# A transformer decoder on one core: stages begin per unit, sums go by block, and VectorE makes the low halves of V's weight at a change of layer

## The diff under test

- `norm_pass` takes statistics of its own only in passes 1 and 2. Those of pass 3 are taken per unit in cross attention, one turn after the unit's update.
- Cross attention and the layers wait for the pass before the norm pass (`pass_done`), and GpSimd's staging of each unit waits for the normalising of that unit (`ln_step`).
- GpSimd zeroes the two tiles of spread probabilities ahead of norm pass 2 instead of after norm pass 3.
- The first W_low is made in six chunks instead of one instruction.
- At a change of layer chunks 4 and 5 of W_low are made by VectorE instead of GpSimd, with a semaphore of their own.
- The sum with y and the store of the result go in four pieces (units 0 to 19, then four units each), as the last blocks are done.

```diff
@@ -512,7 +514,9 @@
             def next_weights(l, g):
 
                 if g == 2:
-                    sp.wait_ge(attnw_split, l * QKV_CHUNKS + QKV_CHUNKS)
+                    sp.wait_ge(attnw_split, l * 4 + 4)
+                    hold(sp)
+                    sp.wait_ge(attnw_split_v, l * 2 + 2)
                     hold(sp)
                 a = (g - 2) * BANK
                 sp.dma_start(W[:, a:a + BANK], attn_w[bass.ds(l + 1, 1), :, a:a + BANK].rearrange("o p n -> p (o n)"))\
@@ -528,9 +532,11 @@
             sp.wait_ge(probs_zero, 1)
             all_layers(sp, turns, next_weights)
 
-            sp.wait_ge(pass_done, PASSES_BEFORE_LAYERS + 1)
-            sp.dma_start(out.rearrange("b t d -> t b d"), XA[:, :].rearrange("t (b d) -> t b d", d=D)).then_inc(out_sem, 16)
-            sp.wait_ge(out_sem, 16)
+            for i, (a, b) in enumerate(((0, 5 * FB), (5 * FB, 6 * FB), (6 * FB, 7 * FB), (7 * FB, UNITS))):
+                sp.wait_ge(summed, i + 1)
+                sp.dma_start(out[a:b].rearrange("b t d -> t b d"), XA[:, a * D:b * D].rearrange("t (b d) -> t b d", d=D))\
+                  .then_inc(out_sem, 16)
+            sp.wait_ge(out_sem, 4 * 16)
 
 
         @block.gpsimd
@@ -598,6 +604,7 @@
 
                 def stage(w):
                     n, u = w.n, w.u
+                    pool.wait_ge(ln_step, u + (3 * UNITS + 1))
                     pool.wait_ge(C.xT_ps.sem, C.xT_ps.before(n, 1))
                     hold(pool)
                     pool.tensor_copy(xa[:, 0:D], cols(XB, u * D, D))
@@ -625,6 +632,8 @@
                 def stage(w):
                     n, u = w.n, w.u
                     pool.wait_ge(C.xT_ps.sem, C.xT_ps.before(n, 1))
+                    if w.kind == "entry":
+                        pool.wait_ge(ln_step, u + (5 * UNITS + 1))
                     if w.behind is not None:
                         pool.wait_ge(CF.upd.sem, CF.upd.of(w.behind, 1))
                     hold(pool)
@@ -746,12 +755,10 @@
                     t.unit(newton, 0)
                     t.unit(stage, 2)
                     t.unit(unit_length, 0, 1)
-                    t.refill(split_low, 4)
                     t.unit(bias, -1, 0)
                     t.unit(unit_length, 0, 2)
                     t.unit(rotate_sum, 1, 0)
                     t.unit(rotate_sum, 1, 1)
-                    t.refill(split_low, 5)
                     t.unit(bias, -1, 1)
                     t.unit(rotate_sum, 1, 2)
                     t.unit(unit_length, 0, 3)
@@ -775,16 +782,18 @@
 
             norm_pass(1)
             self_attention(1)
-            norm_pass(2)
-            cross_attention(3)
-            norm_pass(3)
-
-            pool.wait_ge(pass_done, PASSES_BEFORE_LAYERS)
+            pool.wait_ge(pass_done, 2)
             pool.memset(PTF[0], 0.0)
             pool.memset(PTF[1], 0.0).then_inc(probs_zero, 1)
+            norm_pass(2)
+            cross_attention(2)
+            norm_pass(3)
+
             pool.wait_ge(attnw_high, QKV_CHUNKS)
-            pool.tensor_tensor(W_low[:, :], W[:, 0:QKV], W_high[:, :].bitcast(FP32), ALU.subtract)\
-                .then_inc(attnw_split, QKV_CHUNKS)
+            for c in range(QKV_CHUNKS):
+                a = slice(c * BANK, (c + 1) * BANK)
+                pool.tensor_tensor(W_low[:, a], W[:, a], W_high[:, a].bitcast(FP32), ALU.subtract)\
+                    .then_inc(attnw_split if c < 4 else attnw_split_v, 1)
             pool.wait_ge(ffnw_high, 1)
             pool.tensor_tensor(WF_low[:, :], F1[:, :], WF_high[:, :].bitcast(FP32), ALU.subtract).then_inc(ffnw_split, 1)
             layers()
@@ -1126,7 +1135,7 @@
             act.wait_ge(ffnw_in, 16)
             act.activation(WF_high[:, :], F1[:, :], ACT.Copy).then_inc(ffnw_high, 1)
             act.wait_ge(down_in, 16 * LAYERS)
-            act.wait_ge(pass_done, PASSES_BEFORE_LAYERS)
+            act.wait_ge(pass_done, PASSES_BEFORE_LAYERS - 1)
             layers()
 
 
@@ -1155,7 +1164,7 @@
                     for o in range(UNITS // NU):
                         dve.wait_ge(x_in[o], 16)
                         unit_stats(o)
-                else:
+                elif k == 2:
                     with dve.Fori(0, UNITS // NU) as o:
                         unit_stats(o)
 
@@ -1281,8 +1290,14 @@
                     dve.wait_ge(C.y_ps.sem, C.y_ps.of(n, 1))
                     dve.tensor_tensor(cols(XA, u * D, D), cols(XA, u * D, D), YCROSS, ALU.add).then_inc(C.updated.sem, 1)
 
+                def statistics(w):
+                    n, u = w.n, w.u
+                    dve.wait_ge(C.updated.sem, C.updated.of(n, 1))
+                    dve.bn_stats(cols(stats, u * 6, 6), cols(XA, u * D, D)).then_inc(ln_step, 1)
+
                 def turn_cross(t):
                     t.run(store_o, 3, 0)
+                    t.run(statistics, 4)
                     t.run(store_pT, 2, 0)
                     t.run(recip, 2, 2)
                     t.run(store_o, 3, 1)
@@ -1426,6 +1441,23 @@
                     m = w.n
                     dve.wait_ge(CF.down_ps.sem, CF.down_ps.of(m, 1))
                     dve.tensor_tensor(block_of(w), block_of(w), PTP[:, :], ALU.add).then_inc(CF.upd.sem, 1)
+
+                def add_input(w):
+
+                    if w.kind != "drain":
+                        return
+                    m, a = w.n, (w.u if w.u > 4 else 0) * (FB * D)
+                    b = (w.u + 1) * (FB * D)
+                    dve.wait_ge(CF.upd.sem, CF.upd.of(m, 1))
+                    dve.tensor_tensor(XA[:, a:b], XA[:, a:b], XB[:, a:b], ALU.add).then_inc(summed, 1)
+
+                def split_low(l, c):
+
+                    dve.wait_ge(attnw_high, l * QKV_CHUNKS + (c + 1))
+                    hold(dve)
+                    a = slice(c * BANK, (c + 1) * BANK)
+                    dve.tensor_tensor(W_low[:, a], W[:, a], W_high[:, a].bitcast(FP32), ALU.subtract)\
+                        .then_inc(attnw_split_v, 1)
 
                 def turns(t):
                     t.unit(flip, -4)
@@ -1459,9 +1491,11 @@
                     t.unit(rotate, 0, 3)
                     t.unit(norm2, 0, 1)
                     t.unit(flip, -2)
+                    t.refill(split_low, 4)
                     t.unit(clamp, 0)
                     t.unit(evac_low, 1)
                     t.unit(rowmax, -1, 0)
+                    t.refill(split_low, 5)
                     t.unit(rowmax, -1, 1)
                     t.unit(below, -1, 0)
                     t.unit(rotate, 1, 0)
@@ -1499,6 +1533,7 @@
                     t.unit(clamp, 2)
                     t.unit(evac_low, 3)
                     t.unit(rowmax, 1, 0)
+                    t.block(add_input, -4)
 
                 all_layers(dve, turns)
 
@@ -1509,8 +1544,6 @@
             norm_pass(3, XA, XB)
             dve.wait_ge(down_in, 16 * LAYERS)
             layers()
-            dve.wait_ge(CF.upd.sem, CF.upd.of(LAYERS * NFB - 1, 1))
-            dve.tensor_tensor(XA[:, :], XA[:, :], XB[:, :], ALU.add).then_inc(pass_done, 1)
 
 
         @block.tensor
@@ -1762,7 +1795,7 @@
                 def project(w, c, *freed):
                     n, p = w.n, w.p
                     if w.opens:
-                        pe.wait_ge(attnw_split, w.layer * QKV_CHUNKS + (c + 1))
+                        pe.wait_ge(attnw_split, w.layer * 4 + (c + 1))
                     for f in freed:
                         if f:
                             pe.wait_ge(f.sem, f.value)
@@ -1780,7 +1813,7 @@
                 def project_v(w, c, *freed):
                     n, p = w.n, w.p
                     if w.opens:
-                        pe.wait_ge(attnw_split, w.layer * QKV_CHUNKS + (c + 5))
+                        pe.wait_ge(attnw_split_v, w.layer * 2 + (c + 1))
                     for f in freed:
                         if f:
                             pe.wait_ge(f.sem, f.value)
@@ -1979,9 +2012,9 @@
             pe.wait_ge(selfw_in, 32)
             self_attention(1)
             pe.wait_ge(attnw_in, 16)
-            cross_attention(3)
+            cross_attention(2)
             pe.wait_ge(down_in, 16 * LAYERS)
-            pe.wait_ge(pass_done, PASSES_BEFORE_LAYERS)
+            pe.wait_ge(pass_done, PASSES_BEFORE_LAYERS - 1)
             layers()
 
 
```

More of the change, by code:

```diff
@@ L192, in build @@
         out_sem = sem("out_sem")
+        summed = sem("summed")
         const_made = sem("const_made")
@@ L204, in build @@
         attnw_split = sem("attnw_split")
+        attnw_split_v = sem("attnw_split_v")
         ffnw_split = sem("ffnw_split")
```

## The program it belongs to

```python
x = x + attn(layernorm(x), Wq, Wk, Wv, Wo, bo)        # causal, 16 heads of 8
x = x + xattn(layernorm(x), ctx, Wq, Wk, Wv, Wo)      # 16 heads of 64 over ctx_1024
y = layernorm(x)
for i in range(6):                                     # local attention, window 32, 16 heads of 64
    y = attn_layer(shift_tokens(y), Wqkv[i], q_scale[i], k_scale[i], Wo[i]) + y
    y = ffn_layer(shift_tokens(y), ln_g[i], ln_b[i], W1[i], b1[i], W2[i], b2[i]) + y
x = x + y
# attn_layer: q, k of unit length per head, times a scale, rotary; softmax in a window; times v; times Wo
# ffn_layer: layernorm, W1 (128 -> 2*341), a * gelu(gate), W2 (341 -> 128)
```

## The kernel as it stood

| | before |
|---|---|
| time, median of 3 | 3843.95 us (3843.27 to 3847.53) |
| the profiled execution's own time | 3851.72 us |
| its span | 3849.9 us |
| granted TensorE clock, mean | 0.977 |
| busy: TensorE matmul / VectorE / ScalarE / GpSimd | 93% / 82% / 71% / 71% |
| norm pass 2, from the last update of self attention to the first matmul of cross attention | 366.9 to 388.1 us |
| norm pass 3, from the last update of cross attention to the first matmul of the layers | 853.8 to 887.2 us |
| the last matmul ends; the last sum starts; the span ends | 3835.6; 3836.3; 3849.9 us |

### One profiled run, no edit

One profiled execution on the slowest core, in us unless ns is written; L12 is line 12 of the kernel. 1 busy time (PEld: TensorE's weight loads), 2 busy tenths in 40 slices (PEclk: granted clock), 3 DMA queues, 4 the chain that ended last, 5 costly groups with the idle time before them and its releaser, 6 DMA issues.

```text
span 3849.9 us, 142351 instructions
## 1 busy us (share of the span) xinstructions
PE 3576.6 (93%) x52352; PEld 2869.6 (75%) x52352; DVE 3148.8 (82%) x4969; ACT 2731.4 (71%) x6586; POOL 2726.1 (71%) x3418
## 2 busy tenths in 40 slices
PE   5997999986999999999999999999999999999996
PEld 3775788864678777777777777778777777777875
DVE  6887454557999989998899988999889988899993
ACT  3664666655777777777777777777777777777773
POOL 3554233327888888887888878888788887888871
PEclk9998999997999999999999999999999999999997
DMA  2000000000111111111111111111111111111111
GB/s 96 0 0 4 1 0 0 0 22 16 43 42 44 43 40 44 42 44 44 40 44 42 44 44 40 44 41 44 44 40 44 42 44 43 41 39 36 42 34 43
DMA packets 132976, 134.76 MB, mean 35 GB/s; under 512 B 72481, under 2 KB 83234, under 8 KB 132130
## 3 DMA queue, kind: packets, MB, share of 16 engines
q1 hardware_dynamic: 132386, 126.85, 13.5%
HBM read 24.05 MB, written 2.10 MB: 7 GB/s over the span
## 4 chain that ended last, share of the span: by engine, by line
PE 66%; issue 9%; DVE 9%; POOL 6%; SPq 5%; DMA 2%; ACT 1%; DVEq 1%; POOLq 0%; ACTq 0%
PE bank L1526 7%; PE bank L1846 7%; PE bank L1806 6%; PE bank L1528 6%; PE bank L1527 6%; PE bank L1830 5%; PE bank L1857 5%; PE bank L1677 3%; SPq L480 3%; POOL rsb L641 2%; DVE tu L1321 2%; DMA V<-PTs 2%; PE bank L1691 2%; PE bank L1714 2%; PE bank L1724 2%
## 5 line engine op out<-in xcount | busy, mean ns | idle before, releaser
L641 POOL TENSOR_TENSOR rsb<-tu 128x512 f32<-128x512 f32 x768 | 994.6, 1301 | 138.4 <-DVE tu L1321 73.2
L1321 DVE TENSOR_TENSOR tu<-bank,tabs 128x1024 f32<-128x1024 f32 x768 | 918.3, 1215 | 79.9 <-ACT sq L944 38.8
L672 POOL TENSOR_TENSOR rsb<-rsb,rn 128x512 f32<-128x512 f32 x576 | 599.2, 1044 | 7.1
L981 ACT ACTIVATE P<-bank,nb,rn 128x64 f32<-128x64 f32 x1536 | 489.4, 429 | 111.3 <-POOL nb L663 55.6
L1526 PE MATMUL bank<-W_high,yTh 128*128 128x512 f32 x1152 | 524.2, 455 | 33.9 <-issue 15.5
L1806 PE MATMUL bank<-ident,rsb 128*128 128x128 f32 x3072 | 454.4, 278 | 30.7 <-POOL rsb L672 25.6
L679 POOL TENSOR_TENSOR P<-P,ri 128x1024 f32<-128x1024 f32 x192 | 368.1, 1917 | 140.1 <-DVE ri L1364 139.7
L1528 PE MATMUL bank<-W_high,yTl 128*128 128x512 f32 x1152 | 460.2, 399 | 0.0
L1527 PE MATMUL bank<-W_low,yTh 128*128 128x512 f32 x1152 | 459.9, 399 | 0.0
L1806 PEld LDWEIGHTS bank<-ident,rsb 128*128 128x128 f32 x3072 | 349.8, 141 | 110.4 <-issue 39.4
L1857 PE MATMUL bank<-W,OT 128*128 128x128 f32 x3072 | 378.4, 277 | 2.1 <-ACT OT L996 2.1
(11 more groups left out here) (162 smaller groups left out, 8314.4 us busy)
## 6 DMA issues: line engine op xcount, KB each, us to landing
QP<-PTs SPq DMA_DIRECT2D x672, 64.0 KB, 2.0
V<-PTs SPq DMA_DIRECT2D x672, 64.0 KB, 2.0
W<-attn_w_dram SPq DMA_DIRECT2D x30, 256.0 KB, 2.9
xs<-XB SPq DMA_DIRECT2D x48, 128.0 KB
xs<-XB SPq DMA_DIRECT2D x48, 127.0 KB
W<-attn_w_dram SPq DMA_DIRECT2D x5, 512.0 KB, 4.1
XA<-x_dram SPq DMA_DIRECT2D x4, 512.0 KB, 6.0
W<-cross_w_dram SPq DMA_DIRECT2D x1, 2048.0 KB, 10.3
```

The costliest lines, as they stand in the source:

```text
L641: pool.tensor_tensor(r, t[:, 0], t[:, 1, :, ::-1, :], ALU.add).then_inc(C.rsum.sem, 1)
L672: pool.tensor_tensor(r, r, rn[:, k:k + 8].unsqueeze(2).to_broadcast([T, 8, DH]), ALU.mult).then_inc(C.normed.sem, 1)
L981: e = act.activation(pv[:, h], SPS[r][:, c * 2 * WIN:(c + 1) * 2 * WIN].rearrange("t (b k) -> t b k", b=2), ACT.Exp, bias=nb[:, r * 8 + c: ...
L1321: dve.tensor_tensor(t, ps, tb, ALU.mult).then_inc(C.rotated.sem, 1)
```

## Timing with the edit

Run time went down by 0.85%.

| | before | after |
|---|---|---|
| time, median | 3843.61 us (3839.47 to 3847.53, 4 runs) | 3809.77 us (3802.31 to 3819.46, 4 runs) |
| ratio, after to before | | 0.9915, 95% interval 0.9893 to 0.9938 |
| profiled execution, own time and span | 3851.72, 3849.9 us | 3819.46, 3817.7 us |
| mean granted TensorE clock | 0.977 | 0.984 |
| last update of self attention starts; first matmul of cross attention | 366.6 to 388.1 | 365.4 to 382.1 |

The medians lie 33.8 us apart, the profiled spans 32.2 us. Each time is of one execution, and those of one kernel differ by up to some 20 us, so single microseconds are read from stretches of the traces, not from the times.

A forecast was written before the change was run, and what follows sets the result against it. The prediction took TensorE's standstills at the seams between stages as what bounds the kernel. Gains of 11.6 + 4.6 + 9.5 + 2 less 1 us lost make 26.7 us, hence 3817 us, range 3809 to 3825.

The forecast's parts named there:

- The terms at the seams: Between stages and after the last: TensorE's waits shrink, by 11.6 us, 4.6 us and 9.5 us.
- entry to cross attention: Before cross attention: staging per unit removes GpSimd's 4.66 us idle wait for VectorE's whole pass; 4.6 us gained.
- entry to the layers: Before the layers: statistics and zeroing moved earlier leave ScalarE's high halves and six W_low chunks setting the start; 11.6 us gained.
- The end: After the last block: last sum 0.69 us for 4.42, last store 256 KB for 2 MB; 9.5 us gained.
- Statistics in cross attention: Inside cross attention: 32 statistics of 0.28 us on VectorE, an engine half busy there; 1 us lost.
- strongest case against itself: VectorE's new work all on the path, 9 us plus 3.5 us at five layer changes: 3844 us; within 0.2% had 0.04.
- Change of layer: At five layer changes: two 1.30 us pieces leave gapless GpSimd for VectorE, mostly covered; 2 us gained.
- The price of a piece on VectorE: At a change of layer: each W_low piece moved from GpSimd was estimated at 0.7 us on VectorE.

The follow-up runs named there:

- a second series: The changed kernel, unedited, timed again on a second chip beside the kernel before: 3812.20 us against 3847.67 us, ratio 0.991.

## Afterwards

### Why the prediction was right, and where its terms were off

The prediction was 3817 us, 3809 to 3825, and 3809.77 us was measured, 0.8 us inside the low edge of the range. The forecast gain of 26.7 us lies 7 us under the measured 33.8, though inside its interval of 24 to 41 us. The terms at the seams were right in mechanism and size. That the time still fell just inside the range is in part luck: the four runs behind the median spread over 17 us, and a second series gave 3812.20 us.

**The main cause.** TensorE's waits at the seams between stages, and the tail after the last one, got shorter by 4.7 us (entry to cross attention), 12.5 us (entry to the layers) and 10.1 us (the end): 27.3 us together. These are differences of means over eight profiles, of kernels with and without the part in question; each part repeats within 0.6 us. The changed kernel was 33.8 us faster by its medians (ratio 0.9915, 0.9893 to 0.9938). Of it, the parts at the two norm passes alone gave a ratio of 0.9942 (0.9927 to 0.9957), and the sums and stores by block alone 0.9978 (0.9968 to 0.9987). With the two weight chunks back on GpSimd, everything else as changed, the ratio stayed at 0.9918 (0.9906 to 0.9931). The two groups alone add up to a loss of 0.0080 in the ratio, and this kernel, which has both and not the move, shows 0.0082.

**Entry to the layers: 11.6 us forecast, 12.5 measured, by the mechanism named.** The forecast was that the wait would no longer be for VectorE's statistics but for the chain of the weight: load, ScalarE's high halves, GpSimd's low halves. It is: in the trace after, GpSimd idles 2.67 us for ScalarE's high halves, then subtracts for 7.45 and 1.84 us, and stages. What paid can be read off GpSimd's list, which leads to the first matmul. Before:

```profile
862.37 0.24 POOL L557 TENSOR_SCALAR rstd<-mv 128x8 f32<-128x8 f32 x1 [20.20 <-DVE mv L1164]
...
874.81 1.80 POOL L783 MEMSET QP<- 128x2048 f32 x1 [4.53 <-DVEq L1175]
```

After:

```profile
849.23 0.24 POOL L563 TENSOR_SCALAR rstd<-mv 128x8 f32<-128x8 f32 x1 [12.83 <-DVE mv L1173]
...
859.80 7.45 POOL L795 TENSOR_TENSOR W_low<-W,W_high 128x512 fp32r<-128x512 f32 x6 [2.67 <-ACT W_high L1134]
```

Its 1/std starts 1.4 us after the last update instead of 8.9, which gives 7.5 us: the statistics. The zeroing is gone, 3.5 us. Before, GpSimd also stood idle 4.53 us until VectorE's whole normalising pass was over (the signal of L1175) and only then went on to the zeroing and W_low; after, it idles 2.67 us for the high halves instead, which gives 1.9 us. The six chunks of W_low take 7.45 us for the 6.65 us of the one instruction (7.8 had been forecast), which costs 0.8. Together this is 12.1 us, the difference between these two profiles from the last update to the first staging. So two waits matter, and they differ: that W_low no longer waits for the end of the pass paid, while the staging per unit gained little here. In this profile VectorE had normalised all units by 867.3, ahead of the staging at 868.95; in the other four profiles of kernels with these parts the staging began 0.1 to 0.4 us before VectorE was done.

**Entry to cross attention: 4.6 us forecast, 4.7 measured.** Here staging per unit is the whole gain. GpSimd had idled 4.66 us for VectorE's pass to end, and after the change it stages at once, while the last eight units are still to be normalised. The zeroing costs nothing there, as it lies under VectorE's statistics.

**The end: 9.5 us forecast, 10.1 measured.** The sum on the path fell from 4.42 to 0.69 us as forecast. The store of the whole result, 2 MB, had landed 8.7 us after its issue. The last store was taken at the 2.9 us of a load of 256 KB, and it landed in 2.3 us, which is the 0.6 us by which this term was short. The Trainium skill, "DMA: Bandwidth & Descriptors", section "Anatomy of one DMA — SWDGE (gpsimd) path", gives about 2.0 us fixed and the bytes at 436 GB/s, an estimate of 2.6 us for 256 KB; these transfers are issued by SyncE and not by GpSimd, and the trace has 2.3 us for the store and 2.9 us for the load.

**Statistics in cross attention: 1 us lost was forecast.** Over the profiles cross attention took 468.0 us in the mean with them (465.7 to 470.1) and 466.3 without (465.4 to 466.7): 1.7 us, with more scatter than difference. The forecast's strongest case against itself had all 9 us of the statistics on the path. It did not come about: VectorE's busy time in the stage rose from 225.2 to 234.7 us of 466, and it has room for it.

**Change of layer: 2 us forecast, and this is the term left open.** The forecast was that two subtractions of 1.30 us would leave GpSimd, which works almost without a gap there, for VectorE at an estimated 0.7 us, and be mostly covered. Moved alone, with the rest as before, they gave 6.5 us (interval 2 to 11). On top of the other parts, the kernel with them on VectorE and the one with them on GpSimd stand at ratios of 0.991 and 0.9918, 3 us apart, with intervals that contain each other's value. The stretches around the five changes of layer took 633.4 us in the mean of three profiles with the chunks on VectorE and 634.7 in the mean of four with them on GpSimd; the whole stretch of the layers took 2939.9 and 2944.3 us. Not making them at all gave 2.9 us more, with intervals that overlap. So the measures of the move lie between 1 and 6.5 us, and only the largest is clear of nothing; the 2 us forecast is among them, and the runs do not fix it closer. The case against had VectorE lose 3.5 us at each change, 17.5 us in all: this is excluded, as the move alone made the kernel faster.

The price of a piece on VectorE was off. In the timeline after, at the first change of layer, VectorE's first subtraction takes 1.68 us where 0.7 had been estimated, and the second first waits 0.67 us for ScalarE (over the five changes the first takes 1.40 to 1.68 us and the second 0.75 or 0.76):

```profile
1347.53 1.68 DVE L1459 TENSOR_TENSOR W_low<-W,W_high 128x512 fp32r<-128x512 f32 x1
...
1351.02 0.76 DVE L1459 TENSOR_TENSOR W_low<-W,W_high 128x512 fp32r<-128x512 f32 x1 [0.67 <-ACT W_high L1043]
```

The clamp that stands behind the first one in VectorE's list comes after it, ScalarE's root after the clamp, and GpSimd waits 1.24 us for the root instead of 0.64 us. That this gives back a part of what GpSimd was freed of is read from this one chain; no run shows its size. GpSimd after, and then before:

```profile
1346.13 2.53 POOL L650 TENSOR_TENSOR rsb<-tu 128x512 f32<-128x512 f32 x2
1349.91 0.24 POOL L655 TENSOR_TENSOR newt<-guess 128x32 f32<-128x32 f32 x1 [1.24 <-ACT guess L962]
```

```profile
1365.12 0.24 POOL L646 TENSOR_TENSOR newt<-guess 128x32 f32<-128x32 f32 x1 [0.64 <-ACT guess L953]
```

Nor was GpSimd the fuller engine. Before, over the two blocks around each change of layer, it was busy 82% of the time and VectorE 86%.

**What the sum misses.** 26.7 us were forecast and 33.8 measured, with an interval of about 24 to 41 us. The seams give 27.3 us, of 25.7 forecast. Cross attention takes 1.7, the move gives 1 to 6.5. What is left, 2 to 7 us, was not located. The stretch of the layers scatters from 2937 to 2949 us over kernels whose code differs little there, and four executions do not average that out. That the sum lay 7 us from the median is no proof of a further gain, as the interval begins at 24 us.

### What to carry to other kernels

Where the main engine is over nine tenths busy inside the stages, read its idle time at the seams between them. There the terms are durations of the list ahead of the first instruction of the next stage, and they add up: 27 us here, forecast within 6%. Take off that list what the stage before can do in spare time (statistics, zeroing), let the next stage start per unit, look for every wait on the end of a whole pass (here W_low waited for one that it did not need), and store as blocks get done. Then ask what the chain hangs on next. Here it is the load of a 2 MB weight, issued when the last reader is done, 8.7 us. An earlier load would gain at most the 2.7 us that GpSimd idles ahead of W_low, as its list of 1/std ends only at 857.1.

Work moved from one engine that is four fifths busy to another that is busier still was worth little here, and its own duration did not price it. Where runs of one kernel differ by 20 us, compare stretches of the traces rather than times. Short stretches repeat within 0.6 us, but a long stage scatters by as much as the effects that one looks for in it.

### What the runs showed of the hardware

VectorE and GpSimd slow each other. The same eight normalisations of VectorE took 2.27 us while GpSimd did small work, and 8.09 us where they met GpSimd's W_low subtractions (9.61 us in the kernel with only the entries changed). GpSimd's six subtractions were not slowed there: 1.27 to 1.30 us each, as at the changes of layer. VectorE's subtraction of 128x512 took 1.40 to 1.68 us when it began beside GpSimd's rotation sum, and 0.76 us where it did not, and a GpSimd copy that ran beside that one took 0.74 us instead of 0.29. These durations fit what is said in the Trainium skill, "SBUF — State Buffer", section "SBUF: two separate sides": VectorE and GpSimd share a pair of ports that is locked for a whole instruction, for VectorE's instructions in a two-port mode, or with two SBUF inputs against a GpSimd instruction that reads SBUF. In the drain the sum of one block, the first instruction below, met GpSimd's subtraction of 128x512 and took 1.74 us, and that subtraction took 1.63 us for the usual 1.30; the next sum met nothing and took 0.68 us. Two lines of the timeline after:

```profile
3800.26 1.74 DVE L1452 TENSOR_TENSOR XA<-XA,XB 128x512 f32<-128x512 f32 x1
...
3810.38 0.68 DVE L1452 TENSOR_TENSOR XA<-XA,XB 128x512 f32<-128x512 f32 x1
```

TensorE's granted clock is at its lower level (0.5, that is 1.2 GHz) over the first 3 us of cross attention and of the layers, before and after the change, and the shorter waits neither cost nor gained anything that can be seen through it. After the entry to the layers it was 0.52 over the first 18 us before the change (887 to 905 us) and 0.51 over the first 9 us after it (869.5 to 878.5 us), where it then rose and fell back once (0.55 from 881.5 to 884.5 us). The time from the first matmul of the layers to the first update by the feed-forward was all the same: 215.4 us before and 214.6 us after, and 215.2 us in the mean both over the three profiles with a wait of some 34 us and over the five with one of some 21 us.
